# Projections of a masked attention layer: the turned input comes from the host's copy and is normalised on GpSimd, instead of being turned on TensorE

### What is the reference?

```python
h = maximum((x - mean(x)) / sqrt(var(x) + 1e-5), 0)      # over the 512 features
q, k, v = h @ Wq + bq, h @ Wk + bk, h @ Wv + bv           # 8 heads of 64
scores = einsum('bqhd,bkhd->bhqk', q, k) / 8 + (1 - adj) * -1e9
attn = softmax(scores)
out = einsum('bhqk,bkhd->bqhd', attn, v).reshape(16, 1024, 512)
return x + out @ Wo + bo
```

### Which lines change?

The program receives a second copy of x with its last two axes swapped (made on the host). Each of batches 1 to 15 loads its turned copy (2 MB) into a tile `xT`, at the beginning of the batch before it. The row statistics are made two batches ahead from the rows of x as before; their means and scales are stored to a small DRAM tensor `stat_d`, element by element from a layout with tokens on partitions, and read back as two rows of 1024 broadcast to all partitions. GpSimd subtracts the one and multiplies by the other, in 16 operations of 128x512 per batch. ScalarE applies the maximum and rounds to the high part from SBUF, VectorE makes the low part in one operation from SBUF. Batch 0 is still turned on TensorE. To make room, `v_out` becomes two buffers of two v tiles each in place of one of eight, so each part's buffer must have been stored before part i+2 is written; the q and k tiles of slot 1 of the attention stage are allocated in that stage. The loads of x rows move to behind the first v part, and the loop over batches is one iteration shorter with one more step written out.

```diff
+            def load_turned(b):
+                if isinstance(b, int) and b == 0:
+                    sp.wait_ge(w_lo_made, 4)
+                else:
+                    sp.wait_ge(hT_lo_made, b * T + T)
+                sp.dma_start(xT[:, :, :], x_turned[b + 1].rearrange("(c p) n -> p c n", p=P)).then_inc(xT_loaded, 16)
+
+            def store_rows(b):
+                sp.wait_ge(ln_steps, (b - 1) * LN_OPS + LN_OPS)
+                with nc.allow_non_contiguous_dma(reason="two vectors of 1024"):
+                    sp.dma_start(stat_d[b, 0].rearrange("(t p) -> p t", p=P), mv[:, :, 0]).then_inc(stat_stored, 16)
+                    sp.dma_start(stat_d[b, 1].rearrange("(t p) -> p t", p=P), rstd[:, :]).then_inc(stat_stored, 16)
+
+            def load_rows(b):
+                sp.wait_ge(stat_stored, b * 32 + 32)
+                after(sp, h_scaled, b * H_OPS)
+                for i in range(2):
+                    sp.dma_start(row_bc[:, i, :], stat_d[b + 1, i].rearrange("(a n) -> a n", a=1).partition_broadcast(P)).then_inc(rows_loaded, 16)
...
+                if left:
+                    load_turned(b)
+                    if not masks_beside(b):
+                        load_rows(b)
                 for j in range(J):
+                    if masks_beside(b) and j == LN1_AT:
+                        sp.wait_ge(ln_steps, T)
+                        load_x(2)
+                    if masks_beside(b) and j == LN1_AT + 1:
+                        store_rows(1)
+                    if masks_beside(b) and j == LN1_AT + 3:
+                        load_rows(0)
+                    if left >= 2 and j == LN_AT + 1:
+                        store_rows(b + 2)
                     sp.wait_ge(qk_hi_made, b * J + (j + 1))
                     sp.dma_start(qk_d[b, j // 2, 2 * (j % 2)], hi_out[:, j % 2, :].bitcast(F32)).then_inc(qk_stored[j % 2], 16)
...
                 for i in range(V_PARTS):
-                    ts = slice(i * (T // V_PARTS), (i + 1) * (T // V_PARTS))
-                    sp.wait_ge(v_made, b * T + ts.stop)
-                    sp.dma_start(v_d[b, :, :, ts.start * P:ts.stop * P].rearrange("a p n -> p a n"),
-                                 v_out[:, :, ts, :].rearrange("p a t n -> p a (t n)")).then_inc(v_stored, 16)
-                if left >= 2:
-                    load_x(b + 2)
+                    sp.wait_ge(v_made, b * T + (i + 1) * VT)
+                    sp.dma_start(v_d[b, :, :, i * VT * P:(i + 1) * VT * P].rearrange("a p n -> p a n"),
+                                 v_out[:, i % 2].rearrange("p a t n -> p a (t n)")).then_inc(v_stored[i % 2], 16)
+                    if left >= 3 and i == 0:
+                        sp.wait_ge(ln_steps, (b + 1) * LN_OPS + T)
+                        load_x(b + 3)
...
+            def normalise(b):
+                pool.wait_ge(xT_loaded, b * 16 + 16)
+                wait_apart(pool, rows_loaded, b * 32 + 32, pool_passed)
+                for h, cols in halves():
+                    for c in range(C):
+                        nc.gpsimd.tensor_tensor(xT[:, c, cols], xT[:, c, cols], row_bc[:, 0, cols], ALU.subtract).then_inc(less_mean, 1)
+                    wait_apart(pool, less_mean, b * H_OPS + (h + 1) * C, pool_passed)
+                    for c in range(C):
+                        nc.gpsimd.tensor_tensor(xT[:, c, cols], xT[:, c, cols], row_bc[:, 1, cols], ALU.mult).then_inc(h_scaled, 1)
...
+            def next_hi(b, t):
+                act.wait_ge(v_ready, b * T + (t + 1))
+                act.wait_ge(h_scaled, b * H_OPS + C * (t // (T // 2) + 1))
+                cols = slice(t * P, (t + 1) * P)
+                nc.scalar.activation(hT_hi[:, :, cols], xT[:, :, cols], ACT.Relu).then_inc(hT_hi_made, 1)
...
-                    if left and j == LN_AT:
-                        sqrt(b + 1)
-                    if left and j > LN_AT:
-                        relu_ln(b + 1, range(T)[3 * (j - LN_AT - 1):3 * (j - LN_AT)])
+                    if masks_beside(b) and j == LN1_AT:
+                        sqrt(1)
+                    if left >= 2 and j == LN_AT:
+                        sqrt(b + 2)
...
+            def next_lo(b, t):
+                dve.wait_ge(hT_hi_made, b * T + T + (t + 1))
+                cols = slice(t * P, (t + 1) * P)
+                nc.vector.scalar_tensor_tensor(out=hT_lo[:, :, cols], in0=xT[:, :, cols], scalar=0.0,
+                                               in1=hT_hi[:, :, cols].bitcast(F32), op0=ALU.max,
+                                               op1=ALU.subtract).then_inc(hT_lo_made, 1)
...
-                after(dve, v_stored, b * 64)
                 for t in range(T):
+                    part = t // VT
+                    if t % VT == 0:
+                        after(dve, v_stored[part % 2], b * (16 * V_PARTS // 2) + 16 * (part // 2))
                     dve.wait_ge(v_ready, b * T + (t + 1))
...
                     if left:
-                        turned_lo(b + 1, t)
+                        next_lo(b, t)
...
                     mm.then_inc(v_ready, 1)
-                    if left:
-
-                        turn(b + 1, t)
```

More of the change, by code:

```diff
@@ L77, in load_qk @@
     if n < 4:
-        sp.dma_start((q_hh, q_ll)[low][tops[h], slot].bitcast(F32),
+        sp.dma_start((q_hh, q_ll)[low][slot][tops[h]].bitcast(F32),
                      qk_d[b, pair, (QHI, QLO)[low], :, half * BANK:(half + 1) * BANK]
@@ L81, in load_qk, with project_stage @@
     else:
-        sp.dma_start(k_hl[tops[h], slot, :, low * BANK:(low + 1) * BANK].bitcast(F32),
+        sp.dma_start(k_hl[slot][tops[h], :, low * BANK:(low + 1) * BANK].bitcast(F32),
                      qk_d[b, pair, (KHI, KLO)[low], :, h * BANK:(h + 1) * BANK]
                      .rearrange("(h p) n -> p h n", h=2)).then_inc(qk_loaded[slot], 16)
-def project_stage(nc, sh, ctx_outer, io, scratch, keep, early):
+def project_stage(nc, sh, ctx_outer, io, scratch, x_turned, keep, early):
     x, adj, Wq, bq, Wk, bk, Wv, bv, Wo, bo = io
-    qk_d, v_d = scratch
+    qk_d, v_d, stat_d = scratch
     mask, Wo_hi, Wo_lo, bo_bc, ident = keep
@@ L93, in project_stage @@
     J = 2 * PAIRS
+    V_PARTS = 4
+    VT = T // V_PARTS
     with ExitStack() as ctx:
@@ L108, in project_stage @@
         lo_out = sb("lo_out", [P, 2, sh.N], F32R)
-        v_out = sb("v_out", [P, PAIRS, T, P], F32)
+        xT = sb("xT", [P, C, sh.N], F32)
+        row_bc = sb("row_bc", [P, 2, sh.N], F32)
+        v_out = sb("v_out", [P, 2, PAIRS, VT, P], F32)
         bv_bc = sb("bv_bc", [P, sh.D], F32)
@@ L151, in project_stage @@
         qk_stored = [sem(f"qk_stored{i}") for i in range(2)]
-        v_stored = sem("v_stored")
-        v_flat = v_out[:, :, :, :].rearrange("p a t n -> p (a t n)").rearrange("p (w c n) -> p w c n", w=2, c=C)
+        v_stored = [sem(f"v_stored{i}") for i in range(2)]
+        xT_loaded = sem("xT_loaded")
+        stat_stored = sem("stat_stored")
+        rows_loaded = sem("rows_loaded")
+        less_mean = sem("less_mean")
+        h_scaled = sem("h_scaled")
+        pool_passed = sem("pool_passed1")
+        w_flat = xT[:, :, :].rearrange("p c n -> p (c n)").rearrange("p (w c n) -> p w c n", w=2, c=C)
         W_raw = [a[:, :, :].bitcast(F32).rearrange("p a n -> p (a n)").rearrange("p (c n) -> p c n", c=C)
-                 for a in (hi_out, lo_out)] + [v_flat[:, 0], v_flat[:, 1]]
+                 for a in (hi_out, lo_out)] + [w_flat[:, 0], w_flat[:, 1]]
         W_scale = [-1.0 / 8.0, 1.0, 1.0, 1.0]
@@ L161, in project_stage @@
         FIRST = [range(0, T // 2), range(T // 2, T)]
-        LN_AT = 4
+        LN_AT = 6
+        LN1_AT = 2
+        H_OPS = 2 * C
         block = ctx.enter_context(nc.Block())
@@ L191, in load_x @@
             def load_x(b):
-                sp.wait_ge(h_turned, b * T)
                 sp.dma_start(xs[:, :, :], x[b].rearrange("(t p) n -> p t n", p=P)).then_inc(x_loaded, 16)
-            V_PARTS = 4
+            def load_turned(b):
[14 more added lines that the diff above has]
+                    sp.dma_start(row_bc[:, i, :], stat_d[b + 1, i].rearrange("(a n) -> a n", a=1).partition_broadcast(P)).then_inc(rows_loaded, 16)
             def step(b, left):
@@ L211, in step @@
                 for i in range(V_PARTS):
-                    ts = slice(i * (T // V_PARTS), (i + 1) * (T // V_PARTS))
-                    sp.wait_ge(v_made, b * T + ts.stop)
-                    sp.dma_start(v_d[b, :, :, ts.start * P:ts.stop * P].rearrange("a p n -> p a n"),
-                                 v_out[:, :, ts, :].rearrange("p a t n -> p a (t n)")).then_inc(v_stored, 16)
-                if left >= 2:
-                    load_x(b + 2)
+                    sp.wait_ge(v_made, b * T + (i + 1) * VT)
[4 more added lines that the diff above has]
+                        load_x(b + 3)
+            sp.wait_ge(h_turned, T)
             load_x(1)
@@ L222, in _ @@
                 sp.wait_ge(qk_stored[i], 32 * (J // 2) * B)
-            sp.wait_ge(v_stored, 16 * V_PARTS * B)
```

(62 more changed lines are left out.)

### Where does the old version spend its time?

One profiled execution on the slowest core, in us unless ns is written; L12 is line 12 of the kernel. 1 busy time (PEld: TensorE's weight loads), 2 busy tenths in 40 slices (PEclk: granted clock), 3 DMA queues, 4 the chain that ended last, 5 costly groups with the idle time before them and its releaser, 6 DMA issues.

```text
span 3802.6 us, 85989 instructions
## 1 busy us (share of the span) xinstructions
PE 3754.3 (99%) x33280; PEld 2601.8 (68%) x33280; DVE 2548.9 (67%) x5124; ACT 2178.2 (57%) x3607; POOL 1315.4 (35%) x1158
## 2 busy tenths in 40 slices
PE   7999999999999999999999999999999999999998
PEld 6888888888875666666666666666666666666665
DVE  5344433433428777777777777777777777777775
ACT  3232232232317777776777677767777677767774
POOL 0000000000004544545445445454454545444544
PEclk9999999999999999999999999999999999999999
DMA  6544544445445555555555555555555555555553
GB/s 238 188 188 160 204 181 171 190 174 188 188 166 154 153 154 153 159 152 153 158 151 159 153 149 162 149 157 153 153 159 150 154 157 151 160 152 150 160 150 97
DMA packets 295022, 617.84 MB, mean 162 GB/s; under 512 B 29200, under 2 KB 61968, under 8 KB 294672
## 3 DMA queue, kind: packets, MB, share of 16 engines
q1 hardware_dynamic: 294672, 613.01, 52.3%
HBM read 411.57 MB, written 201.33 MB: 161 GB/s over the span
## 4 chain that ended last, share of the span: by engine, by line
PE 69%; DVE 0%; DMA 0%; issue 0%; ACT 0%; DVEq 0%; SPq 0%
PE o_ps L765 25%; PE s_ps L736 19%; PE t_ps L750 15%; PE y_ps L777 10%; DMA k_hl<-qk_scratch 0%; DVE probs L672 0%; DVE pT L683 0%; DVE xy L696 0%; DVE oT_lo L690 0%; DVE low L672 0%; ACT oT_hi L645 0%; DVE recip L678 0%; DVEq L60 0%; SPq L60 0%
## 5 line engine op out<-in xcount | busy, mean ns | idle before, releaser
L604 POOL TENSOR_SCALAR probs<-probs,recip 128x1024 f32<-128x1024 f32 x1024 | 1153.7, 1127 | 2458.8 <-DVE recip L678 2458.8
L672 DVE CUSTOM_DVE_ANT_0 probs<-s_ps,mask 128x1024 f32<-128x1024 f32 x1024 | 1246.6, 1217 | 59.2 <-PE s_ps L736 59.1
L630 ACT ACTIVATE probs<-probs,low 128x1024 f32<-128x1024 f32 x1024 | 1182.3, 1155 | 98.4 <-DVE low L672 98.4
L636 ACT COPY pT<-t_ps 128x512 f32<-128x512 f32 x1024 | 601.7, 588 | 659.9 <-PE t_ps L750 649.5
L765 PE MATMUL o_ps<-pT,v_sb 128*64 128x512 f32 x4096 | 963.1, 602 | 0.9 <-DVE pT L683 0.9
L683 DVE COPY pT<-t_ps 128x512 f32<-128x512 f32 x1024 | 698.2, 682 | 393.2 <-PE t_ps L750 378.2
L750 PEld LDWEIGHTS t_ps<-ident,probs 64*128 64x128 f32 x16384 | 636.9, 138 | 429.3 <-issue 364.5
L750 PE MATMUL t_ps<-ident,probs 64*128 64x64 f32 x16384 | 704.7, 225 | 10.7 <-DVE pT L683 10.6
L736 PE MATMUL s_ps<-k_hl,q_hh 64*128 64x512 f32 x4096 | 687.4, 411 | 5.5 <-PEq L94 4.2
L765 PEld LDWEIGHTS o_ps<-pT,v_sb 128*64 128x64 f32 x4096 | 260.4, 136 | 393.3 <-issue 367.6
L363 DVE SCALAR_TENSOR_TENSOR lo_out<-qk_ps,bqk,hi_out 128x1024 fp32r<-128x1024 f32 x128 | 164.4, 1284 | 434.6 <-ACT hi_out L274 434.6
(11 more groups left out here) (60 smaller groups left out, 3874.7 us busy)
## 6 DMA issues: line engine op xcount, KB each, us to landing
k_hl<-qk_scratch SPq DMA_DIRECT2D x512, 256.0 KB, 4.2
qk_scratch<-hi_out SPq DMA_DIRECT2D x128, 512.0 KB, 2.6
qk_scratch<-lo_out SPq DMA_DIRECT2D x128, 512.0 KB, 2.6
q_hh<-qk_scratch SPq DMA_DIRECT2D x256, 256.0 KB, 4.0
q_ll<-qk_scratch SPq DMA_DIRECT2D x256, 256.0 KB, 4.2
v_sb<-v_scratch SPq DMA_DIRECT2D x128, 512.0 KB, 4.9
v_scratch<-v_out SPq DMA_DIRECT2D x64, 512.0 KB, 2.9
xy<-in_x SPq DMA_DIRECT2D x128, 256.0 KB, 2.7
```

The costliest lines, as they stand in the source:

```text
L604: nc.gpsimd.tensor_scalar(probs[:, j, :], probs[:, j, :], recip[:, j:j + 1], 1.0, ALU.mult, ALU.mult).then_inc(normed, 1)
L630: nc.scalar.activation(probs[:, j, :], probs[:, j, :], ACT.Exp, bias=low[:, j:j + 1], scale=-1.0, accum_out=total[:, j:j + 1]).then_inc(ex ...
L636: nc.scalar.copy(pT[:, slot, hd, :, (2 * qt + 1) * HD:(2 * qt + 2) * HD], t_ps[1][:, :].rearrange("p (t n) -> p t n", t=T)).then_inc(kept[ ...
L672: nc.vector.tensor_tensor_reduce(probs[:, j, :], s_ps[k % 2][:, :], mask[:, qt, :], 1.0, 3.0e38, ALU.add, ALU.min, low[:, j:j + 1]).then_i ...
```

### How fast was the old version?

| | before |
|---|---|
| median of 3 runs | 3804.04 us (3803.81 to 3804.43) |
| the profiled execution's own time | 3804.41 us |
| its span in the trace | 3802.6 us |
| PE busy over the span | 3754.3 us (99%) |
| DVE busy / ACT busy / POOL busy | 2548.9 / 2178.2 / 1315.4 us |
| PE, stretch 520.00 to 589.10 us | 69.10 us busy of 69.10 |
| DVE / ACT / POOL in that stretch | 27.87 / 19.48 / 0.00 us busy |
| DMA in that stretch | 0.48 of its engines' time, 182 GB/s |
| granted TensorE clock in that stretch | 1.00 |

### What happened to the run time?

New time over old: 1.0025, so close to no change.

| | before | after |
|---|---|---|
| median of 11 runs each | 3804.78 us (3803.58 to 3807.06) | 3814.7 us (3807.66 to 3818.95) |
| ratio to before | 1 | 1.0025, 95% interval 1.0016 to 1.0035 |
| profiled execution, span | 3802.6 us | 3816.8 us |
| v matmuls of the last batch end at (span) | 1136.3 us | 1145.4 us |
| PE busy | 3754.3 us (99%) | 3720.9 us (97%) |

TensorE's busy time fell by 33.4 us, and the kernel became 10 us slower. The profiled execution after is the slowest of the 11 (3818.95 us), so its span is 14.2 us longer than that of before, where the medians differ by 9.9 us.

The account below looks back on a forecast made before the run. The prediction took TensorE to bound the projection stage. From 3804 us it took 55 us for transposes and added 13 us for stalls behind the statistics stores, giving 3762 us, range 3746 to 3790.

Parts of the forecast that it names:

- TensorE bounds the stage, and the transposes cost 0.46 us a v tile: Projection stage: TensorE is busy without a gap; dropping transposes saves 3.7 us a batch, 55 us over 15 batches.
- GpSimd, ScalarE and VectorE keep up: Projection batches: GpSimd's 16 operations take 21 us, ScalarE loses eight row passes, VectorE's work stays the same.
- 0 to 4 us a batch, likeliest 1: Loop batches: v evictions for tiles 4 and 6 may wait for their stores, and TensorE behind them, over 13 batches.
- The term of 13 us: Time given back to stalls behind the statistics stores: likeliest 1 us in each of 13 loop batches.
- GpSimd ahead of the v tiles: Projection batches: GpSimd ends about 40 us into the batch, before the v tiles ask for its results.
- The attention stage does not change: Stage after the projection: claimed to keep its time, so it adds nothing to the forecast sum.
- The other side: Strongest slower case: element stores hold the queue well over 10 us, each batch stalls about 5 us, 3814 us; slower 0.05.

### Why was the prediction wrong?

**The cause of the measured outcome.** Two parts of the change met: the statistics stores of 2 x 1024 single elements, which occupy the DMA engines for about 12 us a batch, and a v buffer cut from eight tiles to two parts of two, which makes VectorE, and behind it TensorE, wait for the first part's store. With the statistics stored in runs of 32 B alone the kernel took 3760.9 us, with a buffer for each of the four v parts alone it took 3767.0, and the change as it stands took 3814.7. Either edit takes all of the loop's loss away: 65.3 us a batch in place of 68.8. (The first is a measurement and no fix: with its stores the rows come back in another order and with other values.) The rest of the loss is in batch 0, and only the long runs take part of that away too.

Put in the forecast's own terms, from the traces: 3804 us, less 58 for the transposes, plus 46 for the stalls of batches 1 to 13, 22 for batch 0 and 5 in the attention stage gives 3819, and the traced execution, the slowest of 11, took 3818.95.

**TensorE bounds the stage, and the transposes cost 0.46 us a v tile: right.** The forecast put the period without them at 65.4 us. With either edit it is 65.28, against 69.15 before, so they cost 0.48 us a tile and 58 us over 15 batches, where the forecast had 55. Transposes overlap with the matmuls around them, so their cost shows from one v tile's start to the next, and not in their own busy time.

**GpSimd, ScalarE and VectorE keep up: right in the loop, not in batch 0.** GpSimd's operations took 1.29 us each, 16 of them 20.7 us a batch. In one batch the rows landed at 612.24 us, so GpSimd was done at about 633, some 12 us ahead of ScalarE's first use of the result at 644.70. With the statistics in runs of 32 B TensorE never waits in the loop.

**"0 to 4 us a batch, likeliest 1" for waits behind the statistics stores: the step that failed.** The term of 13 us was 46: 3.5 us a batch on average over 13 batches. That the v evictions would wait for their stores was right, for tile 4 and for tile 6, but only the wait at tile 4 reached TensorE. The size was wrong, and the mechanism only in part right. The forecast read 2.54 us for an issue of 512 elements as what such elements cost SyncE and put 10 us a batch on SyncE. In the changed kernel the two issues take 0.38 and 0.44 us. What takes the time are the DMA engines: after these issues they move 31 to 55 GB/s for 12 us, and all that is issued behind them lands late, v part 0 after 11.2 us instead of some 3. Before, the two issues of 1 MB of weights ahead of that element load took nearly as long as its own:

```profile
3.18 2.45 SPq L169 DMA_DIRECT2D v_out<-in_L_gnn_Wv  x1
5.67 2.45 SPq L169 DMA_DIRECT2D v_out<-in_L_gnn_Wo  x1
8.15 2.54 SPq L178 DMA_DIRECT2D bqk<-in_L_gnn_bq  x1
```

So the row of 2.54 us did not give the price of its elements; that SyncE was held there by what was still outstanding in the queue is my reading. The Trainium skill, in "DMA: Bandwidth & Descriptors", Specifications, puts the smallest transfer for line rate at 512 B. The trace agrees in direction, as the engines moved under 60 GB/s in the 12 us behind the 4 B packets; where the limit lies no run here shows, and the 128 packets of 32 B landed after 1.4 us.

The stated range failed by itself as well: 4 us in each of 13 batches give 3804 - 55 + 52 = 3801 us, and it ended at 3790.

**A wait costs more than its length.** The loop's loss of 45.6 us (894.1 against 848.5 with runs of 32 B) is 30.5 us of idle TensorE and 15.1 us of longer busy time. Of the latter I estimate 10 us for the lower clock, granted behind five of the 13 waits, with matmuls 0.43 us apart instead of 0.23, and 5 us for the restart behind each wait. The forecast named no such price. The wait of 2.02 us with low clock behind it lengthened its batch by 3.9 us, the one of 3.01 us without it by 3.3.

**Batch 0 was left out of the sum: the second failed step.** The forecast put stalls in 13 loop batches only. Batch 0 went from 66.7 to 85.1 us, 22 us over the 62.8 that it would take without its transposes. There the element stores stand in front of q/k stores in the middle of the q/k steps, and an adjacency load, an x load, the turned load and the rows share the queue. ScalarE's eviction of `j` = 4 waited 10.97 us for a store (7.75 with the statistics in runs of 32 B), and SyncE was held for 5.31 and 5.42 us in two issues. The first is the store that took 0.44 us to issue in the loop:

```profile
58.94 0.38 SPq L220 DMA_DIRECT2D stat_scratch<-mv  x1
59.36 5.31 SPq L221 DMA_DIRECT2D stat_scratch<-rstd  x1
64.72 5.42 SPq L250 DMA_DIRECT2D qk_scratch<-hi_out  x1
```

Of the 22 us, 13.6 went with the packets (batch 0 took 71.5 us with runs of 32 B). In that kernel's batch 0 TensorE is still idle for 6.8 us, where it was idle for 1.2 before: 4.1 us wait for q/k evictions, which wait for stores, and 2.7 for v evictions. 1.2 us of the latter go back to GpSimd: VectorE's low part waited for ScalarE's high part, that waited for GpSimd, and the eviction of v tile 1 stood behind them:

```profile
90.62 1.87 ACT L326 ACTIVATE hT_hi<-xT 128x512 fp32r<-128x512 f32 x3 [6.26 <-POOL xT L287]
...
91.29 1.05 DVE L421 SCALAR_TENSOR_TENSOR hT_lo<-xT,hT_hi 128x512 fp32r<-128x512 f32 x1 [2.54 <-ACT hT_hi L326]
92.26 0.68 DVE L456 TENSOR_TENSOR v_out<-v_ps,bv_bc 128x512 f32<-128x512 f32 x1
```

So the forecast's GpSimd ahead of the v tiles did not hold in batch 0. That the q/k waits left there come from the extra volume is argued, and no run isolated it.

**"The attention stage does not change": nearly.** It was 5.1 us longer in the traced execution. 3.4 of them are in the first batch of the stage, where TensorE waited 1.9 us for a load of k (0.6 before) and the granted clock of the first 50 us was 0.88 in place of 0.95; 1.7 are in the last, where it was 0.79 from 3786 to 3794 us in place of 1.00. The stalls of the loop are not the reason, as the kernel with four v parts, which has none, took 2667.3 us there too. With runs of 32 B the trace, of its fastest execution, has 2663.1, 0.9 us from before. No run isolated this.

**The other side.** The strongest way to a slower kernel was named: element stores that hold the queue for over 10 us, 5 us of stall a batch, 3814 us. The 12 us behind the stores bear out its mechanism. That its total meets the 3814.7 us is luck: the make-up is 3.5 us in each of the 13 loop batches plus 22 in batch 0. It deserved more than a chance of 0.05, since the queue's behaviour with single-element stores had not been seen in any row.

### What carries over to other kernels?

Price a transfer by its packets and not by its bytes: 8 KB in 2048 single elements held up all that stood behind them in the queue, a 2 MB load so that it landed 16.4 us after issue, where it took 9.5 behind the same 8 KB in runs of 32 B. When a change shrinks a buffer and lengthens the queue in front of its store at once, compute the landing time of each store against the moment its buffer is needed again, in the loop and in the first batch separately. The order of loads matters as much as their sum: with the statistics in runs of 32 B, four loads of 5 MB in one row in front of a q/k store cost 39 us in a kernel that hid them when the 2 MB of x were issued behind the first v part and not behind the last.

### What did the runs show of the hardware?

- Behind two stores of 1024 single 4 B elements to DRAM the DMA engines were occupied for about 12 us at 31 to 55 GB/s. In the kernel with four v parts such stores landed 10.3 and 11.9 us after issue; the same bytes in 128 packets of 32 B each landed after 1.4 us.
- In the loop the issue of a store of 1024 single elements took 0.38 and 0.44 us, that of a 512 KB q/k store 0.33 and that of a 2 MB load 0.41. The same element store took 5.31 us in batch 0, and one of the 2 MB loads 3.87 us, issued at 648.93 us behind element stores. One long issue in a trace is not the price of its own elements.
- A wait of 2.02 us on TensorE was followed by about 3.4 us at the lower clock (granted clock 0.57 over the 4 us behind it), a wait of 3.01 us in the same trace by none (1.00). In all, five of 13 such waits had it.
